# Expert results weighted as they are made, and attention rows normalised in place behind the expert tiles

**Profile.** How to read it: one execution, slowest core, us unless ns; L and a number is a source line. 1 busy time by engine, 2 the same in 40 slices (tenths; PEclk the granted TensorE clock), 3 DMA queues, 4 the chain that set the end, 5 groups by cost and what they waited for, 6 DMA issues and landing times.

```text
span 1036.1 us, 24203 instructions
## 1 busy us (share of the span) xinstructions
PE 912.7 (88%) x6626; PEld 645.8 (62%) x6626; DVE 897.4 (87%) x1804; ACT 752.2 (73%) x1974; POOL 282.5 (27%) x475
## 2 busy tenths in 40 slices
PE   4999985889888998988998988899799999999784
PEld 3877763666666666666666666666456666666574
DVE  6778776999999999999999999999478878877486
ACT  3544445999999999999999999999633433333454
POOL 3000001323332333233100110011256666666200
PEclk9999996999999999999999999999899999999889
DMA  6988976586758566766586464743123333333492
GB/s 206 330 290 296 293 282 172 113 180 149 148 131 195 138 147 146 181 157 125 120 116 129 104 139 95 146 84 82 31 88 112 105 111 107 108 107 108 140 298 85
DMA packets 89648, 157.76 MB, mean 152 GB/s; under 512 B 19612, under 2 KB 48796, under 8 KB 89564
## 3 DMA queue, kind: packets, MB, share of 16 engines
q1 hardware_dynamic: 80544, 137.52, 52.0%
q0 software_dynamic: 9056, 19.67, 6.1%
HBM read 104.66 MB, written 52.49 MB: 152 GB/s over the span
## 4 chain that ended last, share of the span: by engine, by line
PE 31%; DVE 25%; ACT 15%; issue 11%; ACTq 1%; DMA 1%; DVEq 0%; SPq 0%; POOLq 0%; POOL 0%
PE bank L1431 12%; DVE Pr_long L1215 7%; DVE nmax L1165 7%; PE bank L1457 6%; PE bank L995 5%; ACT Pr_long L1098 5%; DVE nmax L1183 5%; ACT Pr_short L1112 4%; ACT AT L1125 3%; PE bank L1036 2%; PE bank L1417 2%; PE bank L1444 1%; PE bank L997 1%; DVE nmax L1177 1%; DVE Pr_short L1227 1%
## 5 line engine op out<-in xcount | busy, mean ns | idle before, releaser
L1165 DVE TENSOR_REDUCE nmax<-bank 128x1 f32<-128x1024 f32 (+3 forms) x256 | 260.4, 1017 | 5.8 <-PE bank L997 5.8
L1098 ACT ACTIVATE Pr_long<-bank,nmax 128x1024 f32<-128x1024 f32 (+3 forms) x256 | 252.1, 985 | 9.9 <-DVE nmax L1165 9.8
L1125 ACT COPY AT<-bank 128x512 f32<-128x512 f32 (+3 forms) x384 | 177.2, 493 | 3.8 <-PE bank L1036 1.8
L995 PE MATMUL bank<-Ks_first,Qs_first 128*128 128x512 f32 (+3 forms) x384 | 123.8, 412 | 28.8 <-ACT Pr_short L1112 19.6
L1112 ACT ACTIVATE Pr_short<-bank,nmax 128x128 f32<-128x128 f32 (+3 forms) x256 | 138.3, 540 | 10.0 <-DVE nmax L1183 2.3
L1036 PE MATMUL bank<-ident,Pr_long 128*128 128x128 f32 x832 | 127.5, 280 | 18.4 <-DVE Pr_long L1215 18.3
L868 POOL COPY VO<-Ob 128x64 f32 (+1 forms) x128 | 30.3, 237 | 415.8 <-ACT Ob L1134 415.5
L1431 PE MATMUL bank<-gu_sb,xsT 128*128 x288 | 137.5, 601 | 1.0 <-DVE hid L1611 0.6
L1215 DVE SCALAR_TENSOR_TENSOR Pr_long<-Pr_long,coef 128x1024 f32<-128x1024 f32 (+3 forms) x128 | 137.7, 1076 | 0.0
L995 PE MATMUL bank<-Ks_second,Qs_second 128*128 128x512 f32 (+3 forms) x384 | 119.5, 400 | 20.6 <-ACT Pr_short L1112 20.5
L997 PE MATMUL bank<-maskb,identb 128*128 128x128 bf16 x512 | 118.0, 233 | 0.0
(11 more groups left out here) (172 smaller groups left out, 1648.0 us busy)
## 6 DMA issues: line engine op xcount, KB each, us to landing
q_parts<-PARTS SPq DMA_DIRECT2D x32, 512.0 KB, 3.5
k_parts<-PARTS SPq DMA_DIRECT2D x32, 512.0 KB, 4.4
Qs_first<-q_parts SPq DMA_DIRECT2D x64, 256.0 KB
Ks_first<-k_parts SPq DMA_DIRECT2D x64, 256.0 KB
Qs_second<-q_parts SPq DMA_DIRECT2D x64, 256.0 KB
Ks_second<-k_parts SPq DMA_DIRECT2D x64, 256.0 KB
X<-x SPq DMA_DIRECT2D x8, 512.0 KB, 6.0
xn_dram<-XN SPq DMA_DIRECT2D x8, 512.0 KB, 6.5
```

The source lines that it names most:

```text
L995: nc.tensor.matmul(at[:, c0:c1], Qs[head][:, m, q * P:(q + 1) * P], Ks[head][:, m, c0:c1], start=True, stop=(c1 < N))
L1098: nc.scalar.activation(long_probs(p)[:, m, 0:N], long_slot[m][:, 0:N], ACT.Exp, bias=nmax[:, 4 * p + m:4 * p + m + 1], scale=1.0, accum_ou ...
L1125: nc.scalar.copy(AT[u % 6][:, 0:w], tb[u % BANKS][:, 0:w]).then_inc(unit_out, 1)
L1165: nc.vector.tensor_reduce(nmax[:, 4 * p + m:4 * p + m + 1], long_slot[m][:, 0:N], AX.X, ALU.max, negate=True).then_inc(long_maxed, 1)
```

**Starting point.**

| | value |
|---|---|
| median of 3 runs (lowest, highest) | 1037.18 us (1035.81, 1037.44) |
| the profiled execution: its own time, its span | 1037.87 us, 1036.1 us |
| mean granted TensorE clock | 0.973 |
| busy: TensorE, VectorE, ScalarE, GpSimd | 912.7, 897.4, 752.2, 282.5 us |
| last scatter of results issued; last sum done | 972.3 us; 1032.65 us |
| expert stage, one half reciprocal (128x64) on VectorE | 541 ns |
| tail, one chunk: product with the projection, sum with x (VectorE) | 1.28, 1.23 us |
| tail, one chunk: silu, copies of the turned rows (ScalarE) | 1.06, 1.07 us |

**Computes.**

```python
xn = layernorm(x)
attn = softmax(q1 k1) - softmax(q2 k2) * lmbda          # 8 heads, causal
o = attn @ v
o = o * rsqrt(mean(o * o, groups of 4) + 1e-6) * (1 - L_INIT)
s = o @ wo.T
top_w = softmax(top 2 of (xn @ router_weight.T + router_bias))
gate, up = split(xn @ gate_up_proj[e] + bias)           # clipped at 7
act = (up + 1) * gate * sigmoid(1.702 * gate)
f = sum over the 2 experts: top_w * (act @ down_proj[e] + bias)
out = x + s * silu(f)
```

**Patch.** VO is kept by token (128 partitions x batch x 8 tiles x 256 words), no more by pair of heads. The router's weights travel with the ids through the sort, so that each slot knows its weight; ScalarE multiplies each tile's result by it before the scatter. The sums, epsilons and reciprocals of a pair take 3 tiles, not 4, and the reciprocal is undivided; the square roots are taken on ScalarE at tile 50, not after the last tile. From tile 52 on VectorE normalises one pair of heads per tile, in place in VO. In the tail the two results are only added, by one instruction per chunk, and TensorE turns VO itself; the buffers On are gone.

```diff
 Y_ROWS = TOP_K * T + 2 * P
 ID_WORDS = 16
 SORT_ITS = T // P * TOP_K // NP
-NORM_TILES = 4
+NORM_TILES = 3
+ROOT_TILE = NORM_TILES * B * NH // 2 + 2
 NORMS = QT * 2 * DH // GROUP
 SORT_AT = {1: (0, 1), 2: (2,), 3: (3, 4), 4: (5,), 5: (6, 7)}
...
-        VO = sb("VO", [P, NIT, QT, 2 * DH])
+        VO = sb("VO", [P, B, QT, D])
+        heads_of = VO[:].rearrange("p b t (j u d) -> p b t j u d", u=2, d=DH)
+        def pair_of(it):
+            n = NH // 2
+            if isinstance(it, int):
+                return it // n, it % n
+            return (it >> 2).with_bounds(min_val=0, max_val=B - 1), (it & (n - 1)).with_bounds(min_val=0, max_val=n - 1)
         d1_all = sb("d1_all", [P, B * NH, QT])
         lam_in = sb("lam_in", [P, 4, NH])
...
         row_ids = sb("row_ids", [P, T // P, TOP_K], I32)
-        slot_rows = sb("slot_rows", [P, SLOT_TILES], I32)
+        slots = sb("slots", [P, SLOT_TILES, 2], I32)
+        slot_rows = slots[:, :, 1]
+        slot_weights = slots[:, :, 0].bitcast(F32)
         slot_tokens = sb("slot_tokens", [P, SLOT_TILES], I32)
...
-                            nc.scalar.copy(VO[:, bass.ds(b * (NH // 2), NH // 2), h * CT + i, :],
-                                           vbank[i % 2][:, 0:D].rearrange("p (j d) -> p j d", d=2 * DH)
+                            nc.scalar.copy(VO[:, bass.ds(b, 1), h * CT + i, :], vbank[i % 2][:, 0:D].unsqueeze(1)
                                            ).then_inc(v_ready, 1)
...
                     sp.wait_ge(ids_sorted, 16 * SORT_ITS * NP)
-                    with nc.allow_non_contiguous_dma("one word of each slot"):
-                        sp.dma_start(slot_rows[:], ids_dram[:, 0:1].rearrange("(n p) o -> p (n o)", p=P)
+                    with nc.allow_non_contiguous_dma("two words of each slot"):
+                        sp.dma_start(slots[:], ids_dram[:, 0:2].rearrange("(n p) o -> p n o", p=P)
                                      ).then_inc(rows_known, 16)
...
                         pool.wait_ge(pv_done, credited(it, NP, NP // 2 * (u + 1) - 1 - NP))
-                        nc.gpsimd.tensor_copy(Vj[u][:].unsqueeze(1), VO[:, bass.ds(it, 1), :, u * DH:(u + 1) * DH]
-                                              ).then_inc(vj_ready, 1)
+                        b, j = pair_of(it)
+                        nc.gpsimd.tensor_copy(Vj[u][:].unsqueeze(1).unsqueeze(3),
+                                              heads_of[:, bass.ds(b, 1), :, bass.ds(j, 1), u, :]).then_inc(vj_ready, 1)
                     def keep_rows(it, p):
...
-                            Ob[p % 2][:, P:].rearrange("p (o m d) -> p o m d", o=1, m=2)).then_inc(o_kept, 1)
+                            heads_of[:, bass.ds(b, 1), lo:hi + 1:hi - lo, bass.ds(j, 1), h, :],
+                            Ob[p % 2][:, P:].rearrange("p (o m n d) -> p o m n d", o=1, m=2, n=1)).then_inc(o_kept, 1)
                     steps = [0]
...
                             nc.gpsimd.tensor_copy(sort_slot[:], slot_of[:, tiles, :]).then_inc(row_slot_ready, 1)
-                            nc.gpsimd.tensor_copy(sort_id, row_ids[:, tiles, :].unsqueeze(3).broadcast_to(
-                                [P, NP // 2, TOP_K, ID_WORDS])).then_inc(row_slot_ready, 1)
+                            nc.gpsimd.tensor_copy(sort_id[:, :, :, 1:], row_ids[:, tiles, :].unsqueeze(3).broadcast_to(
+                                [P, NP // 2, TOP_K, ID_WORDS - 1])).then_inc(row_slot_ready, 1)
+                            nc.gpsimd.tensor_copy(sort_weight, weight[:, tiles, :].unsqueeze(3)
+                                                  ).then_inc(row_slot_ready, 1)
                         if p == 1:
-                            pool.wait_ge(row_slot_ready, 2 * it)
+                            pool.wait_ge(row_slot_ready, 3 * it)
...
             silu_table = sb("silu_table", [P, 1], where=ph)
...
             yg = [r.rearrange("p (t k d) -> p t k d", t=CT, k=TOP_K) for r in room]
+            def pair_rows(i):
+                b, j = pair_of(i)
+                return VO[:, b, :, j * 2 * DH:(j + 1) * 2 * DH]
...
-                        pool.wait_ge(y_ready, seen(n // 2, n % 2))
-                        pool.indirect_dma_start(y_dram, bass.IndirectOffsetOnAxis(slot_rows[:, n:n + 1], 0),
+                        pool.wait_ge(y_weighted, n + 1)
+                        pool.indirect_dma_start(y_dram, bass.IndirectOffsetOnAxis(slots[:, n, 1:2], 0),
                                                 ys[n % 2][:], None).then_inc(y_stored[n % 2], 16)
...
                     def turn_norms(c):
-                        pe.wait_ge(on_ready, c + 1)
+                        pe.wait_ge(on_ready, NH // 2 * (c // 2 + 1))
                         pe.wait_ge(onT_ready, 2 * max(c - 1, 0))
                         for k in range(2):
                             for t in range(HT):
                                 for i in range(HC):
                                     n = t * HC + i
-                                    last = nc.tensor.transpose(tbank[c % 2][k][:, n * P:(n + 1) * P],
-                                                               On[c % 2][:, k * HT + t, i * P:(i + 1) * P], ident[:])
+                                    of = VO[:, c // 2, c % 2 * CT + k * HT + t, i * P:(i + 1) * P]
+                                    last = nc.tensor.transpose(tbank[c % 2][k][:, n * P:(n + 1) * P], of, ident[:])
                             last.then_inc(on_turned, 1)
...
                             act.wait_ge(summed, i)
-                        nc.scalar.activation(sq[:], VO[:, i].rearrange("p t d -> p (t d)"), ACT.Square
+                        nc.scalar.activation(sq[:].rearrange("p (t d) -> p t d", t=QT), pair_rows(i), ACT.Square
                                              ).then_inc(squared, 1)
+                    act.wait_ge(rows_known, 16)
+                    def weigh(it, n):
+                        if not there(it, n):
+                            return
+                        m = 2 * it + n
+                        act.wait_ge(y_ready, seen(m // 2, m % 2))
+                        nc.scalar.activation(ys[m % 2][:], ys[m % 2][:], ACT.Copy, scale=slot_weights[:, m:m + 1]
+                                             ).then_inc(y_weighted, 1)
+                    def roots():
+                        act.wait_ge(inverted, NIT)
+                        for b in range(B):
+                            of = norm[:, b * (NH // 2):(b + 1) * (NH // 2), :].rearrange("p i n -> p (i n)")
+                            nc.scalar.activation(of, of, ACT.Sqrt, scale=gain ** 2).then_inc(norm_ready, 1)
                     def step(it, n, e):
                         rows_out(it, n + 2)
                         gate_curve(it, n + 1)
                         act_out(it, n)
+                        weigh(it, n - 1)
                         squares(2 * it + n)
+                        if 2 * it + n == ROOT_TILE:
+                            roots()
                     run_steps(act, step)
...
-                    def first_expert(c):
-                        act.wait_ge(y_loaded[c], 16 * TOP_K)
-                        for t in range(CT):
-                            last = nc.scalar.activation(yg[c][:, t, 0, :], yg[c][:, t, 0, :], ACT.Copy,
-                                                        scale=weight[:, c * CT + t, 0:1])
-                        last.then_inc(ff_half, 1)
                     def out_curve(c):
                         act.wait_ge(ff_ready, c + 1)
                         nc.scalar.activation(yg[c][:, :, 1, :], yg[c][:, :, 0, :], ACT.Silu).then_inc(ft_ready, 1)
-                    act.wait_ge(inverted, 2 * NIT)
-                    for b in range(B):
-                        of = norm[:, b * (NH // 2):(b + 1) * (NH // 2), :].rearrange("p i n -> p (i n)")
-                        nc.scalar.activation(of, of, ACT.Sqrt, scale=gain ** 2).then_inc(norm_ready, 1)
                     nc.scalar.activation(silu_table[:], ident[:, 0:1], ACT.Silu)
                     turned_out(0)
                     turned_out(1)
                     for c in range(NCH):
-                        first_expert(c)
                         out_curve(c)
                         if c + 2 < NCH:
...
+                    def normalise(i):
+                        dve.wait_ge(norm_ready, i // (NH // 2) + 1)
+                        o4 = pair_rows(i).rearrange("p t (a c) -> p t a c", c=GROUP)
+                        r4 = norm[:, i, :].rearrange("p (t a) -> p t a", t=QT).unsqueeze(3).broadcast_to(
+                            [P, QT, 2 * DH // GROUP, GROUP])
+                        nc.vector.tensor_tensor(o4, o4, r4, ALU.mult).then_inc(on_ready, 1)
                     def norms(m):
                         i, part = divmod(m - 1, NORM_TILES)
                         if not 0 <= i < NIT:
+                            i = m - ROOT_TILE - 2
+                            if 0 <= i < NIT:
+                                normalise(i)
                             return
```

(56 more changed lines are left out.)

**Estimate beforehand.** TensorE was taken to pace the expert stage and, after the change, the tail. From 1037.2 us, 18 us gained in the tail and 5 us lost in the expert stage gave 1024 us, range 1017 to 1032.

**Effect.** Run time went down by 1.6%.

The kernel after takes 1019.07 us, the median of 4 runs (1018.49 to 1021.91), beside 1036.66 us before (4 runs, 1035.81 to 1037.44): a ratio of 0.9836, 95% interval 0.9815 to 0.9856, so 17.6 us or 1.6% faster. The profiled execution of after has its own time 1019.26 us and a span of 1017.5 us.

The account below looks back on a forecast made before the run.

Parts of the forecast that it names:

- TensorE would pace the tail: Tail: TensorE's own work, 3.62 + 1.09 us, 4.75 us a chunk with gaps, sets the pace, against 6.52 us before.
- The third projection would start at about 985 us: Tail: starts once the first result rows, landed at 980.4, are summed, curved and multiplied; 993.5 us before.
- The end of the tail: Last projection ends near 1011 us and last sum near 1014, against 1032.6: 19 us saved.
- contention and clock: Tail: loads and stores, now closer together, and a clock dip give back 1 us, leaving 18 us.
- The roots in mid-stage: Expert stage: ScalarE stops 4.75 us (1.28 + 2.19, another load 1.28); less its spare time, TensorE loses about 3.5 us.
- VectorE's denser norms: Expert stage: norms in three tiles, undivided reciprocal, then a product on each of sixteen tiles; fits on average, 1 us allowed.
- the last weighting: End of the expert stage: weighting the last tile delays the scatter by 0.6 us.
- A weighting: Expert stage: adds about 0.45 us a tile to ScalarE, which has room.
- The strongest counter-case: VectorE's longer reciprocal stretches every expert tile by 0.3 us: 72 tiles lose 22 us more, 1046 us; slower: 0.04.

**Why the prediction was right, and which terms were off.**

The forecast was 1024 us (range 1017 to 1032) from 18 us gained in the tail and 5 us lost in the expert stage. 1019.07 us was measured, 17.6 us under before; the same kernel, timed again on another chip, gave 1020.77 us. The direction, the range and the main mechanism held: TensorE paces the tail once the weighting and the normalising are out of it. One wait was left out and several terms were mis-sized. The forecast gained 13 us, the two profiled spans differ by 18.6 us: 2.3 us more came from the tail, 1.5 us less was lost in the expert stage, and 1.8 us lie ahead of both.

**Main cause.** Each chunk of the tail took 6.52 us before, in a ring: ScalarE weights, VectorE adds the second expert and normalises, TensorE turns, ScalarE copies and weights again. The timeline of before shows one round, from 1007.28 to 1013.80 us:

```profile
1007.28 1.71 ACT L1582 ACTIVATE gu_sb<-gu_sb,weight 128x256 f32<-128x256 f32 x4
...
1009.03 1.67 DVE L1713 SCALAR_TENSOR_TENSOR gu_sb<-gu_sb,weight 128x256 f32<-128x256 f32 x4 [1.05 <-ACT gu_sb L1582]
1010.61 1.43 DVE L1706 TENSOR_TENSOR On<-VO,norm 128x256 f32<-128x256 f32 x4
...
1012.10 1.09 PE L1487 MATMUL bank<-ident,On 128*128 128x128 f32 x8 [1.97 <-DVE On L1706]
1012.84 1.07 ACT L1576 COPY OnT<-bank 128x512 f32<-128x512 f32 x2 [1.05 <-PE bank L1487]
...
1013.80 1.71 ACT L1582 ACTIVATE gu_sb<-gu_sb,weight 128x256 f32<-128x256 f32 x4
```

TensorE waited in it, 1.97 us in this round. With weighting and normalising gone from the tail a chunk takes 4.33 us, all of it TensorE's, and from the last scatter to the last sum it is 40.0 us in place of 60.4 us. The weights are the larger part: with the weighting alone moved into the expert stage the kernel was 13.5 us faster (1023.23 against 1036.75 us, 4.93 us a chunk, VectorE busy 19.59 of 19.73 us). With the normalising alone moved there it was 5.7 us faster (1031.03 us, 5.35 us a chunk, in a ring of weighting, sum, silu and copies). Together they gave 17.6 us; the second part adds 7.2 us in the tail to the first (47.2 to 40.0 us), and pays for it in the expert stage.

**TensorE would pace the tail: right, its chunk mis-sized.** The forecast added 3.62 us for the projection and 1.09 us for the transposes and gaps to 4.75 us. In the trace of after the records overlap: the transposes at 999.78 us last 1.04 us and are followed by the projection at 1000.65 us, 0.87 us on. The measured chunk is 4.33 us, and the four chunks from the third projection to the seventh take 17.41 us, not 19.0. The trace of before would have given a better term: there the transposes at 1012.10 us start 0.92 us ahead of the projection at 1013.02, and the last two projections take 7.07 us together, which makes 4.46 us a chunk.

**The third projection would start at about 985 us: late, and the step failed on an order.** It waits for chunk 0's product on VectorE. Before that product VectorE has chunk 1's sum in its program, and chunk 1's load landed at 985.09 us. The forecast chained only chunk 0's own work, which put the start 12.7 us after the last scatter (972.3 us before). It started at 987.57 us, 13.55 us after the scatter; with chunk 0 finished first it was 11.70 us after it, and the last sum came 1.4 us sooner after the scatter. So the order cost 1.85 us, and the forecast came within 0.9 us because its chain was 1 us too long.

**The end of the tail: mis-sized the other way.** 18 us were forecast for the tail, 19 us less 1 us given back to contention and clock. The 19 us do not follow from the forecast's own terms: from 985 us five chunks of 4.75 us and a projection of 3.62 us end at 1012.4 us, not near 1011, and with the product and the sum behind them (2.5 us) the saving is 17.7 us. 20.3 us were measured: 7.6 us up to the third projection, 8.7 us in the next four chunks, 4.1 us behind them. Nothing to speak of was given back: from 992 to 1012 us TensorE was busy at full clock throughout, and loads held only the sums of the first two chunks.

**The roots in mid-stage: right in kind, 3.5 us forecast, 2.5 us measured.** ScalarE stops for 1.28 + 2.19 us, then copies the turned rows that TensorE waits for, and only then loads the gate's table, 1.28 us. The forecast set both loads, less ScalarE's spare time, against TensorE. With the four passes cut to copies of 128x8 the gap of 2.12 us vanishes and the stage is 2.5 us shorter; with full passes that copy and take no root, and so no table load there, the gap is 0.71 us. The Trainium skill, "ScalarE: Activation LUTs", section "What ACT_TABLE_LOAD costs", gives about 1283 ns for the load plus about 1380 ns of drain at each switch. The load agrees to the last digit shown (1.28 us), the drain does not show: in the trace of after the weighting ends at 905.97 us, the load starts at 905.99 and the first root at 907.28 us. By an estimate from the page's figures two switches would be 5.3 us; here they are 2.6 us, and the measurement decides.

**VectorE's denser norms, 1 us allowed; the last weighting, 0.6 us: together 0.9 us.** Set the kernel with the tiny passes in place of the roots beside the one with the weighting alone moved, and the norms in three tiles, the undivided reciprocal (0.94 us, not twice 0.54) and sixteen products of 0.68 us in the expert stage come to 0.4 us (217.65 against 217.26 us). The last scatter follows the last result by 0.82 us (973.20 to 974.02), 0.54 us more than before. With the roots' 2.5 us that makes the 3.5 us of the stage. A weighting took 0.51 us of ScalarE (0.45 forecast) and fitted in. The strongest counter-case, a tile stretched by 0.3 us, did not come: from 840 to 870 us TensorE is busy throughout with 120 matmuls, the pace of before.

**Ahead of both stages: 1.8 us within the scatter of executions.** The profiled execution of after reached the second tile 1.8 us sooner than that of before. Kernels with the same code up to there began the expert stage anywhere from 742.25 to 744.90 us, so the change need not have made it; with one trace of before, that is not shown. Without it the traced gain is 16.8 us. Nor does keeping VO by token show a cost there: the kernels that do so reached the second tile at 752.92 to 755.42 us, the two that keep it by pair at 753.20 and 754.72.

**What to carry to other kernels.**

In a stage where several engines hand a piece round in a ring, take the distance between two starts of the same instruction, not the busy shares, and ask what each engine would need by itself: work that does not depend on the ring's other members (a weight, a normalisation) is worth up to its length there, until another engine sets the pace, and costs little behind a stage that another engine paces (0.9 us here, the roots apart). Here the two parts took 6.52 us a chunk to 4.93 and 5.35 us alone and to 4.33 us together. After the ring is open, look at the order within the slowest but one engine: an instruction that waits for a load should not stand ahead of one that already has all it needs. A function that needs another table stops every copy queued behind it (here for 3.5 us, load and passes), so the copy that others wait for belongs ahead of it where the order allows; this was not tried here.

**What the runs showed of the hardware.**

- A table load of ScalarE took 1.28 us and the next instruction started at once, with no drain beside it. Scaling a result by a value per partition (128x256) took 0.51 us on ScalarE, in all 72 tiles (507 to 512 ns), and no table was loaded between it and the gate's curve. The Trainium skill, "ScalarE: Activation LUTs", section "Table sets: the hidden batching unit", says that cheap functions such as copy are in every set; the trace agrees.
- TensorE's clock after a short idle time was not the same from one execution to the next: a projection of 16 matmuls took 3.72 us after 2.82 us of idle in one execution (granted clock 1.00) and 5.41 us after 2.77 us in another (0.68), with nearly the same work ahead; in the kernel with normalising alone it took 3.72 us after 3.54 us of idle (1.00). The trace of before has both in one execution: with 1.97 us of idle ahead of its transposes a projection took 5.31 us at 999.99 us and 3.62 us at 1013.02 us. What tells them apart is open.
- The start of the expert stage scattered by 2.7 us between executions of identical earlier code, which is more than the roots cost. A term of that size is read from distances within the stage, not from the total.
